# Expert bounds read into registers during routing, expert loops written out, and a layer's first rows loaded one target earlier

## What was changed

In `aggregate`, SyncE issues the next layer's first four loads before it waits for target 23, no longer before it waits for the last one, target 24 (targets are numbered from 0). In `route`, VectorE signals that the bounds are written, and TensorE, ScalarE and SyncE then read the end of every expert into registers there. In `run_experts`, the loop over experts is written out, 8 and 16 bodies instead of 2 and 4 in a hardware loop; the start of an expert is the end of the one before, from a register. VectorE still reads one end per expert, in its place.

```diff
--- before.py
+++ after.py
@@ -830,7 +830,7 @@
 
         def step(k, b):
             t = k * 2 + b
-            if following is not None and past(t + 1):
+            if following is not None and past(t + 2) and not past(t + 1):
                 following.first_loads(sp)
             sp.wait_ge(ready, t + 1)
             sp.dma_start(target[rows(t), :], out[b][:]).then_inc(stored[b], 16)
@@ -1170,6 +1170,13 @@
 
 
 
+
+
+def tile_ends(nc, engine, plan, experts):
+
+    _, ends = nc.values_load_multi_w_load_instructions(plan.bounds[0:1, experts, 1:2].rearrange("p e c -> p (e c)"),
+                                                       engines=[engine.engine], min_val=1, max_val=plan.most)
+    return ends
 
 
 def route(nc, cst, dr, tag, E, logit, plan, expert_weights):
@@ -1211,7 +1218,7 @@
         consts, numbered = sem("consts"), sem("numbered")
         gap_ready, exp_ready, picked, summed, ranked, placed, tokens_known = (
             sem("gap_ready"), sem("exp_ready"), sem("picked"), sem("summed"), sem("ranked"), sem("placed"), sem("tokens_known"))
-        token_ready = sem("token_ready")
+        token_ready, bounds_ready = sem("token_ready"), sem("bounds_ready")
 
         with nc.Block(no_gpsimd_drain=True) as block:
 
@@ -1222,12 +1229,16 @@
                     expert_weights.b1_loaded, 16)
                 for b in range(expert_weights.buffers):
                     load_expert(sp, expert_weights, b, b)
+                sp.wait_ge(bounds_ready, 1)
+                plan.ends_sp = tile_ends(nc, sp, plan, slice(0, E))
 
             @block.scalar
             def _(act):
                 nc.scalar.preload_act_table(ACT.Exp)
                 act.wait_ge(gap_ready, 1)
                 nc.scalar.activation(ratio[:], ratio[:], ACT.Exp).then_inc(exp_ready, 1)
+                act.wait_ge(bounds_ready, 1)
+                plan.ends_act = tile_ends(nc, act, plan, slice(0, E))
 
             @block.tensor
             def _(pe):
@@ -1237,6 +1248,8 @@
                 nc.tensor.matmul(ps_sum[:, 0:NT * E], cst.ones[:], by_expert, start=True, stop=True).then_inc(summed, 1)
                 nc.tensor.matmul(ps_rank[:, 0:NT * E], cst.before[:], by_expert, start=True, stop=True).then_inc(ranked, 1)
 
+                pe.wait_ge(bounds_ready, 1)
+                plan.ends_pe = tile_ends(nc, pe, plan, slice(0, E))
                 for c in range(2):
                     pe.wait_ge(placed, c + 1)
                     for t in range(NT):
@@ -1283,7 +1296,7 @@
                 nc.vector.tensor_copy(plan.bounds[:, :, 1], ends[0:1, :])
                 nc.vector.tensor_tensor(base[:], ends[:], tiles[:], ALU.subtract)
                 dve.drain()
-                nc.vector.tensor_copy(plan.bounds[:, :, 0], base[0:1, :])
+                nc.vector.tensor_copy(plan.bounds[:, :, 0], base[0:1, :]).then_inc(bounds_ready, 1)
 
                 nc.vector.tensor_tensor(upto[:].rearrange("p e t -> p (e t)"), upto[:].rearrange("p e t -> p (e t)"),
                                         ps_sum[:, 0:NT * E], ALU.subtract)
@@ -1412,32 +1425,19 @@
         row_ready, store_begun = sem("row_ready"), sem("store_begun")
         most = max_tiles(E)
 
-        def bounds(engine, e):
-
-            _, (start, end) = nc.values_load_multi_w_load_instructions(
-                plan.bounds[0:1, bass.ds(e, 1), :].rearrange("p e c -> p (e c)"), engines=[engine.engine],
-                min_val=0, max_val=most)
-            return start, nc.s_assert_within(end, 1, most, skip_runtime_bounds_check_because="an expert has a tile")
-
-        def expert_loop(engine, step):
-
-            with engine.Fori(0, E // B) as k:
-                for b in range(B):
-                    step(k * B + b, k, b, *bounds(engine, k * B + b))
+        def expert_loop(step, ends):
+
+            for e in range(E):
+                step(e, e // B, e % B, ends[e - 1] if e > 0 else 0, ends[e])
 
         with nc.Block(no_gpsimd_drain=True) as block:
 
             @block.sync
             def _(sp):
-                def pass_tiles(e):
-                    _, end = bounds(sp, e)
-                    sp.wait_ge(y_ready, end + 1)
-
                 sp.dma_start(b2_all[:], b2.partition_broadcast(P)).then_inc(b2_loaded, 16)
-                with sp.Fori(0, E // B - 1) as k:
-                    for b in range(B):
-                        pass_tiles(k * B + b)
-                        load_expert(sp, weights, k * B + (b + B), b)
+                for e in range(E - B):
+                    sp.wait_ge(y_ready, plan.ends_sp[e] + 1)
+                    load_expert(sp, weights, e + B, e % B)
 
             @block.gpsimd
             def _(pool):
@@ -1510,7 +1510,7 @@
                                                     start=c == 0, stop=c == KH - 1)
                         last.then_inc(y_product, 1)
 
-                expert_loop(pe, step)
+                expert_loop(step, plan.ends_pe)
 
             @block.scalar
             def _(act):
@@ -1530,7 +1530,7 @@
                         nc.scalar.copy(x[:], fetched[:, bass.ds(q % 2, 1), :].rearrange("p a d -> p (a d)")).then_inc(
                             x_ready, 1)
 
-                expert_loop(act, step)
+                expert_loop(step, plan.ends_act)
 
             @block.vector
             def _(dve):
@@ -1557,7 +1557,10 @@
                                                 b2_all[:, bass.ds(e, 1), :].rearrange("p a d -> p (a d)"),
                                                 ALU.add).then_inc(y_ready, 1)
 
-                expert_loop(dve, step)
+                end = 0
+                for e in range(E):
+                    begin, (end,) = end, tile_ends(nc, dve, plan, slice(e, e + 1))
+                    step(e, e // B, e % B, begin, end)
                 total = dve.value_load(plan.bounds[0:1, E - 1, 1:2], min_val=1, max_val=most)
                 dve.wait_ge(store_begun, total + 0)
                 dve.sem_inc(row_ready, 1)
@@ -2122,6 +2125,7 @@
                 plan = Plan()
                 plan.weight = [pb(f"weight{c}", [P, NT]) for c in range(2)]
                 plan.bounds = pb("bounds", [1, experts, 2], I32)
+                plan.most = max_tiles(experts)
                 plan.token, plan.row = (pb(n, [P, max_tiles(experts) + 6], I32) for n in ("token", "row"))
                 return plan
```

## What the kernel has to compute

```python
h = layernorm(x)
for l in range(3):                                   # block 1
    agg = segment_sum(h[src], dst, n) * inv_deg
    h = h @ W_self[l] + agg @ W_neigh[l] + bias[l]
    if l < 2:
        h = relu(h)
x = x + h
...
logits = xn @ Wr + br                                # blocks 2 and 4: two experts per token
top_vals, top_idx = top_k(logits, 2)
w = softmax(top_vals)
for e in range(E):
    y_e = act(xn @ W1[e] + b1[e]) @ W2[e] + b2[e]
    y = y + y_e * w_full[..., e, None]
```

## Baseline

| | |
|---|---|
| time before, median of 3 runs | 1766.2 us (1765.77 to 1766.2) |
| the profiled execution's own time | 1768.76 us |
| its span | 1766.9 us |
| instructions | 34489 |
| TensorE matmul busy | 1476.3 us (84%) |
| VectorE busy | 869.2 us (49%) |
| ScalarE busy | 476.8 us (27%) |
| GpSimd busy | 337.7 us (19%) |
| DMA | 158.41 MB, mean 90 GB/s |

### One profiled run, no edit

One profiled execution on the slowest core, in us unless ns is written; L12 is line 12 of the kernel. 1 busy time (PEld: TensorE's weight loads), 2 busy tenths in 40 slices (PEclk: granted clock), 3 DMA queues, 4 the chain that ended last, 5 costly groups with the idle time before them and its releaser, 6 DMA issues. The chain is left out here.

```text
span 1766.9 us, 34489 instructions
## 1 busy us (share of the span) xinstructions
PE 1476.3 (84%) x8498; PEld 1032.0 (58%) x8499; DVE 869.2 (49%) x2496; ACT 476.8 (27%) x1228; POOL 337.7 (19%) x391
## 2 busy tenths in 40 slices
PE   4795999989998999957999947998997759999920
PEld 3674754457444845536998923445664648898810
DVE  6896743233232467773222257213887542222258
ACT  2464410012000311112444423001222314444421
POOL 3000210012000300013445510000000514545420
PEclk9955999999999999977999979998999569999965
DMA  4000321123111422221323267202221434333344
GB/s 122 0 0 11 99 84 47 50 84 119 48 47 54 128 90 86 84 95 65 113 92 126 80 184 217 71 24 81 72 71 30 156 125 128 121 100 97 124 129 128
DMA packets 134622, 158.41 MB, mean 90 GB/s; under 512 B 16929, under 2 KB 119698, under 8 KB 134258
## 3 DMA queue, kind: packets, MB, share of 16 engines
q1 hardware_dynamic: 122642, 125.59, 22.5%
q0 software_dynamic: 11840, 32.12, 6.1%
q10 hardware_dynamic: 96, 0.20, 0.0%
HBM read 103.12 MB, written 57.93 MB: 91 GB/s over the span
## 5 line engine op out<-in xcount | busy, mean ns | idle before, releaser
L885 PE MATMUL layer_ps<-parts,counts 128*128 128x512 f16 x1875 | 413.4, 382 | 1.3 <-issue 0.6
L885 PEld LDWEIGHTS layer_ps<-parts,counts 128*128 (+1 forms) x1875 | 184.5, 98 | 221.3 <-issue 8.7
L1526 ACT ACTIVATE experts_hT<-experts_ps_h,experts_b_col 128x128 f32<-128x128 f32 x456 | 166.2, 368 | 223.7 <-PE experts_ps_h L1501 142.4
L1509 PE MATMUL experts_ps_y<-experts_rows,experts_hT 128*128 128x256 f32 x688 | 165.0, 381 | 1.3 <-ACT experts_hT L1526 0.9
L1464 POOL DMA_INDIRECT chosen<-experts_y,experts_row x116 | 114.9, 991 | 140.2 <-issue 127.1
L1453 POOL DMA_INDIRECT experts_fetched<-tokens,experts_index x120 | 116.4, 970 | 105.6 <-issue 66.3
L1550 DVE COPY experts_xT<-experts_ps_x 128x256 f32<-128x256 f32 x114 | 48.4, 425 | 174.3 <-PE experts_ps_x L1490 157.6
L1509 PEld LDWEIGHTS experts_ps_y<-experts_rows,experts_hT 128*128 128x128 f32 x688 | 123.5, 191 | 17.4 <-ACT experts_hT L1526 3.7
L786 POOL TENSOR_TENSOR parts<-layer_rest,gru_rows 128x256 f32 (+2 forms) x75 | 54.6, 728 | 406.9 <-DVE layer_rest L761 406.9
L1501 PE MATMUL experts_ps_h<-experts_xT,experts_rows 128*128 128x128 f32 x976 | 122.1, 279 | 11.3 <-issue 10.2
L1501 PEld LDWEIGHTS experts_ps_h<-experts_xT,experts_rows 128*128 128x128 f32 x976 | 118.9, 194 | 19.9 <-issue 16.2
(11 more groups left out here) (310 smaller groups left out, 2072.8 us busy)
## 6 DMA issues: line engine op xcount, KB each, us to landing
experts_rows<-in_L_ffn_w SPq DMA_DIRECT2D x32, 512.0 KB
gru_rows<-x SPq DMA_DIRECT2D x75, 128.0 KB, 2.1
own<-layer_own SPq DMA_DIRECT2D x75, 128.0 KB, 1.7
layer_own_in<-own SPq DMA_DIRECT2D x75, 128.0 KB, 2.1
h<-layer_out SPq DMA_DIRECT2D x50, 128.0 KB, 1.7
gru_rows<-h SPq DMA_DIRECT2D x50, 128.0 KB, 2.1
gru_rows<-chosen SPq DMA_DIRECT2D x50, 128.0 KB, 2.4
combine_y<-chosen SPq DMA_DIRECT2D x50, 128.0 KB, 2.1
```

The source lines that it names most:

```text
L885: last = nc.tensor.matmul(ps[b][:], cst.counts[:, s, bass.ds(t * P, P)], parts[:, s, :], start=s == 0, stop=s == NT - 1)
L1509: last = nc.tensor.matmul(ps_y[:, 0:D], hT[:, c, :], down[b][:, c, :], start=c == 0, stop=c == KH - 1)
L1526: nc.scalar.activation(hT[:, c, :], ps_h[c][:, 0:P], function, bias=b1_col[:, bass.ds(e * KH + c, 1)]).then_inc(hT_ready, 1)
```

## A guess before measuring

The prediction took TensorE to set the pace where the change acts, in the layers and expert stages. Its sum was 1766.2 - 14 (layers) - 12 (experts) = 1740 us, with a range of 1731 to 1754 us.

## On the chip

Run time went down by 1.4%.

The kernel now takes 1741.18 us (median of 4 runs, 1740.14 to 1743.25) against 1765.99 us before: a ratio of 0.9864, with a 95% interval of 0.9852 to 0.9876, or 24.8 us less.

The account below looks back on a forecast made before the run.

Parts of the forecast that it names:

- Layers, forecast 14 us: Two layer changes: loads one target earlier remove the 4.6 us gap and slow 2.2 us behind it, 6.8 us each.
- Experts, forecast 12 us: Expert boundaries: bounds' reads from SBUF cost about 0.78 us each with refill, 17 us in all; moved into routing, 12 go.
- refill: At an expert boundary on TensorE: some 0.10 us extra besides the stall, 2.05 instead of 1.95 us.
- The 0.25 us that the forecast kept at each boundary: Expert boundaries: leaving a loop and entering the next still costs 0.25 us each, so 12 us go.
- the 17 us that were read: Expert stages before the change: total boundary cost of reading two bounds from SBUF, about 0.78 us each with refill.
- the 5.5 us that were kept: Expert stages after the change: remaining cost of leaving and entering loops, 0.25 us at each of 22 boundaries.
- ScalarE's and VectorE's reads beside TensorE's work: Expert stages: these engines' own reads of bounds lie beside TensorE's work; no gain was counted for them.
- The other side, cold code: Expert boundaries: fetching code stalls TensorE 2.0 instead of 0.68 us at 22 boundaries, 29 us more, 1781 us; slower: chance 0.04.

Follow-up runs that it names:

- the two other profiles without the stalls: Changed kernel with ScalarE reading both bounds of each expert in its loop again, 1739.79 us; changed kernel with SyncE's four loads put back, 1752.86 us.

## Looking back

### Why the prediction was right

The forecast was 1740 us, 1731 to 1754 us; measured were 1741.18 us against 1765.99 us before, 24.8 us less. The sum was a gain of 14 us in the layers and of 12 us in the expert stages.

**The main cause.** TensorE, which sets the pace in both places, lost two kinds of delay: two gaps of 4.62 and 4.73 us in which it waited for the next layer's first rows, with a stretch at half clock behind each, and 22 stalls at the start of an expert, 15.0 us in all. After the change neither kind is left in the trace. Of the 27.0 us that the span lost, 18.1 us are idle time and 8.9 us busy time, the latter in good part matmuls that no longer run at the low clock.

**Layers, forecast 14 us: mechanism right, size nearly.** The forecast was that the loads, issued one target earlier, land before TensorE is through with that target, and that the slow matmuls behind the gap are a consequence of it. With the loads alone moved they were issued 5.0 us earlier, the gaps shrank to 0 and 0.36 us, the 25 matmuls behind them took 5.56 instead of 7.62 us, and the layers' stage took 14.4 us less; the kernel took 1750.19 us against 1761.73 us, a gain of 11.5 us (9 to 15). The granted clock, which fell to 0.50 in the gap and stayed there for half of the time of the matmuls behind it, was 1.00 without the gap. What was off is a detail: the rows were to land 0.8 us early, and at one of the two changes of layer they were 0.36 us late.

**Experts, forecast 12 us: the cause right, the price of a boundary not what it was taken for.** The forecast read 15.0 us of stalls and 2 us of refill (a boundary's first products took 2.05 instead of 1.95 us) as the length of the two bounds' read from SBUF. That the reads cause the stalls fits the traces: with the bounds in registers no stall is left, and the stages took 14.1 us less. But the stall isn't the read. The read and the work on its two values take 1.1 us or more at each boundary, and with the loop's branches and computed values the boundary took 1.7 to 2.4 us before; 1.28 us of it lay beside products that TensorE still had queued, and only the rest, 0.2 to 1.1 us, was seen. That is why the parts, put back one by one, don't give shares. With the reads put back into the written-out loops the stalls were 4.6 us and the kernel took 1744.88 us (1761.73 us before, on that chip); with the address and the awaited value computed in registers as well 6.8 us; with TensorE's hardware loop over groups as well 10.6 us; with every engine's loop as before 12.8 us, in the trace of before 15.0 us. By the lengths in the traces the loop without the read, about 1.0 us, would have been covered too; that is an estimate, no run tried it.

**The 0.25 us that the forecast kept at each boundary** for leaving a loop and entering the next: TensorE shows no such cost; at the first boundary of the changed kernel these instructions took 0.4 us and were covered. Here the sum was right by luck. The distances of tile starts exceed the regular 3.73 us by some 24 us in the trace of before, more than the 17 us that were read, and by some 12 us after the change, more than the 5.5 us that were kept (the first distance of each stage left out). At the boundaries the excess fell from 19.8 to 1.7 us; at the other tiles it grew from 4.3 to 10.6 us. So the boundaries gave more than forecast, and new waits elsewhere took a part of it back, as no step of the forecast said. In the two other profiles without the stalls some 8 us of excess remained. Of the waits that the profile lists on TensorE, the largest in the tiles are then for ScalarE (2.2 and 1.3 us), whose own waits for gathered rows grew from 31.0 to 115.6 us. That the gathers set this remainder is inferred from these waits; no run changed them.

**ScalarE's and VectorE's reads beside TensorE's work:** borne out for ScalarE. With its reads put back alone the kernel took 1739.79 us, 21.9 us less than the kernel before beside it, and TensorE showed no stall at an expert. VectorE still reads one bound per expert in the changed kernel; without that read nothing was run.

**The other side, cold code:** written-out bodies were to stall TensorE 2 us each while their code is fetched, for 1781 us. At the 22 boundaries the trace of the change shows no stall that nothing explains, so at this size of code nothing of it is seen.

### What to carry to other kernels

A gap on the engine that sets the pace costs more than its length where the clock falls in it: read the matmuls behind the gap too, here 4.6 us of gap and another 2 us of slow matmuls. Where a load sits in one queue between two stores, see whether it can go ahead of a store and still find its data: here one target earlier was just enough, and no earlier place was tried. A stall that the profile calls "issue" at the head of a loop is only what sticks out from under the queued work. Putting its parts back one at a time tells what each adds at that point, not its share: read the lengths of the register instructions from the trace and set their sum against the time that is covered, here 1.3 to 1.4 us.

### What the runs showed of the hardware

Reading two values from SBUF into TensorE's registers took 0.53 to 0.55 us in the kernel with written-out loops and up to 0.96 us in the kernel before; in the changed kernel's routing 8 values took 1.94 us and 16 values 3.80 us, about 0.24 us each. Between two experts, 1.38 us of such instructions (1.28 us with all loops as before) did not delay TensorE, and what went beyond came out as a stall of that length. The branch of the loop over groups took 214 to 216 ns where it jumped back and 73 and 83 ns where the loop ended. The Trainium skill ("Advanced Engine Details and Errata", Control Flow Timing) gives about 108 ns for a compare-and-branch and about 51 ns for a plain branch. The trace differs, with about twice the figure for a compare-and-branch at the jump and less at the end, so the measurement decides here.
